# A second layer with pairs of heads on 128 partitions and its turned operator stored in runs

**Trace summary.** One profiled execution on the slowest core, in us unless ns is written; L12 is line 12 of the kernel. 1 busy time (PEld: TensorE's weight loads), 2 busy tenths in 40 slices (PEclk: granted clock), 3 DMA queues, 4 the chain that ended last, 5 costly groups with the idle time before them and its releaser, 6 DMA issues. The chain is left out here.

```text
span 7946.2 us, 193906 instructions
## 1 busy us (share of the span) xinstructions
PE 7674.3 (97%) x74372; PEld 5867.1 (74%) x74372; DVE 5891.0 (74%) x8561; ACT 4120.0 (52%) x8995; POOL 1553.4 (20%) x1298
## 2 busy tenths in 40 slices
PE   7999999999999999999988999999999999999999
PEld 5777777777777777777766787787788778778777
DVE  6878787888878787888866667667767676766675
ACT  4555555555555555555544454445445445545543
POOL 1111111111111111111112222222222222222222
PEclk9999999999999999999998999999999999999999
DMA  1110101011111101011111122112212212221221
GB/s 41 38 48 24 48 24 48 24 48 33 40 46 26 48 24 48 24 48 31 42 36 55 49 70 75 57 56 75 67 47 73 75 53 60 75 66 48 75 70 48
DMA packets 95559, 394.69 MB, mean 50 GB/s; under 512 B 14066, under 2 KB 14962, under 8 KB 88883
## 3 DMA queue, kind: packets, MB, share of 16 engines
q1 hardware_dynamic: 95026, 387.29, 17.4%
HBM read 233.09 MB, written 154.14 MB: 49 GB/s over the span
## 5 line engine op out<-in xcount | busy, mean ns | idle before, releaser
L944 DVE STREAM_TRANSPOSE t<-z 96x2784 f32<-96x2784 f32 x384 | 1168.7, 3062 | 519.1 <-PE l_bank L979 436.4
L979 PE MATMUL l_bank<-t,v 96*32 96x87 f32 x21504 | 1322.6, 366 | 16.1 <-DVE t L944 16.1
L955 PEld LDWEIGHTS l_bank<-wv,xn 96*96 96x96 f32 x14336 | 1235.2, 165 | 88.5 <-ACT v L963 45.1
L955 PE MATMUL l_bank<-wv,xn 96*96 96x96 f32 x14336 | 1271.9, 249 | 29.4 <-ACT v L963 29.4
L979 PEld LDWEIGHTS l_bank<-t,v 96*32 96x32 f32 x21504 | 1132.3, 134 | 183.9 <-issue 35.9
L358 POOL TENSOR_TENSOR prob<-prob,rtotal 128x1176 f32<-128x1176 f32 x256 | 559.1, 2184 | 3568.4 <-DVE rtotal L353 3568.4
L240 PE MATMUL l_bank<-xn,wqkv 96*128 96x392 f32 (+1 forms) x3072 | 1080.0, 498 | 45.4 <-ACT q L251 41.8
L938 ACT ACTIVATE z<-a 32x252 f32<-32x252 f32 (+1 forms) x2304 | 928.6, 403 | 372.9 <-DVE t L944 189.6
L240 PEld LDWEIGHTS l_bank<-xn,wqkv 96*128 96x128 f32 (+1 forms) x3072 | 569.5, 189 | 532.8 <-ACT q L251 61.9
L274 PE MATMUL l_bank<-wqkv,xn 96*128 96x192 f32 (+1 forms) x4096 | 781.7, 332 | 0.0
L988 ACT ACTIVATE o<-l_bank 96x435 f32<-96x435 f32 (+1 forms) x768 | 384.9, 510 | 731.3 <-PE l_bank L979 729.7
(11 more groups left out here) (96 smaller groups left out, 10378.2 us busy)
## 6 DMA issues: line engine op xcount, KB each, us to landing
rows<-x_scratch SPq DMA_DIRECT2D x512, 294.0 KB, 3.6
x<-in_x SPq DMA_DIRECT2D x32, 2352.0 KB, 13.0
x_scratch<-x SPq DMA_DIRECT2D x32, 2352.0 KB, 10.6
out<-rows SPq DMA_DIRECT2D x256, 294.0 KB, 3.0
wqkv<-in_w_qkv SPq DMA_DIRECT2D x1, 436.5 KB
wa<-in_w_a SPq DMA_DIRECT2D x1, 364.5 KB, 3.4
mask_sb<-in_mask SPq DMA_DIRECT2D x1, 196.0 KB
rel_sb<-in_rel SPq DMA_DIRECT2D x1, 147.0 KB
```

What stands on the lines that cost most here:

```text
L944: dve.transpose(t[:, hs % TSLOTS, :], z[:, hs % ZSLOTS, :]).then_inc(t_ready, 1)
L955: mm = pe.matmul(VB[kb % 2][0:CH, k * CH:(k + 1) * CH], xn[:, s, kc, f, 2 * row:2 * row + K, :].rearrange("p r x -> p (r x)"), wv[:, kc, c ...
L979: mm = pe.matmul(OB[kb][32 * h:32 * h + 32, k * TC:(k + 1) * TC], v[:, row, HD * h:HD * (h + 1)], turned[:, :, row], start=True, stop=True)
```

**Old kernel.**

- time, median of three runs: 7948.89 us (7947.73 to 7952.66)
- profiled execution: 7947.97 us; span 7946.2 us
- busy over the span: PE 97%, PEld 74%, DVE 74%, ACT 52%, POOL 20%
- the second layer, 4210 to 7946 us of the span: 3736 us, 32 images, 116.8 us each
- busy there: PE 3668.7, PEld 2936.7, DVE 2557.9, ACT 1845.8, POOL 981.2 us
- granted TensorE clock there: 1.00
- DMA there: 22% of 16 engines, 63 GB/s

**Computes.**

```python
v = x @ Wv
vp = jnp.pad(v, ((0, 0), (PAD, PAD), (PAD, PAD), (0, 0)))
patches = jnp.stack([vp[:, i:i + STRIDE * h:STRIDE, j:j + STRIDE * w:STRIDE, :] for i in range(K) for j in range(K)], axis=3)
patches = patches.reshape(Bn, h * w, KK, HEADS, HEAD_DIM)
pooled = x.reshape(Bn, h, STRIDE, w, STRIDE, C).mean(axis=(2, 4))
a = pooled.reshape(Bn, h * w, C) @ Wa + ba
a = a.reshape(Bn, h * w, HEADS, KK, KK) * SCALE
a = jax.nn.softmax(a, axis=-1)
out = jnp.einsum('bnhpq,bnqhd->bnphd', a, patches)
...
for i in range(K):
    for j in range(K):
        acc = acc.at[:, i:i + STRIDE * h:STRIDE, j:j + STRIDE * w:STRIDE, :].add(out[:, :, :, idx, :])
        idx += 1
y = acc[:, PAD:PAD + Hn, PAD:PAD + Wn, :]
return y @ Wp + bp
```

**Change tried.** The second layer is written anew. Heads are paired by parity: partitions 0 to 63 belong to one head of a pair, 64 to 127 to the other, so that the values, `z`, `t` and the product use 128 partitions. Columns are cut into four quarters of 16 words. Values are made for 64 tokens (4 x 16) by 96 channels, two tiles of 64 output rows side by side, and copied into a block-diagonal `vbd`; the product works in six units of two tiles of 64 output rows. ScalarE writes the diagonals of `z` in three kinds (even, odd, even), a kind holding one or two quarters beside each other, and VectorE turns each kind into `t`. The turned operator isn't interleaved: a transpose writes runs of 32 words, and the moving operand of the product reads one word in each 32, that is 128 bytes apart, up to 144 of them for a matmul. Neighbouring rows are accumulated in PSUM, ScalarE and VectorE copy and add the product into `y` (GpSimd only joins the edges of the quarters), and the projection runs over pairs of tiles of 64 rows with three steps of contraction. The bias of the logits goes into the matmul as a 97th row. The rows for the norms are loaded two images ahead into the place of `pooled`, window by window in pieces of 49 words, and ScalarE and VectorE norm them, while GpSimd does the pooling. The diff is cut to its core; lines that are only taken away are left out.

```diff
--- before.py
+++ after.py
...
+        NHP = HEADS // 2
...
+        EVEN_A, ODD, EVEN_B = range(3)
+        KINDS = 3
+        ORDER = [ODD, EVEN_A, EVEN_B]
+        SPREADS = [4, 6, 2]
+        BANDS = [[(0, 1, 0), (0, 2, 1)], [(1, 1, 0), (1, 2, 1), (0, 0, 1)], [(1, 0, 1)]]
+        REGION = [0, NCOL * 32, 2 * NCOL * 32 - 1]
...
+        UNITS = [((0, 0), (1, 0)), ((0, 2), (1, 2)), ((2, 0), (2, 2)),
+                 ((0, 1), (1, 1)), ((0, 3), (1, 3)), ((2, 1), (2, 3))]
...
+        STEPS = [[(m, 0, 3, 2 * m) for m in range(4)] + [(4, 0, 2, 8)],
+                 [(4, 2, 1, 0)] + [(m, 0, 3, 2 * (m - 5)) for m in range(5, 9)] + [(9, 0, 2, 8)],
+                 [(9, 2, 1, 0)] + [(m, 0, 3, 2 * (m - 10)) for m in range(10, 13)] + [(13, 0, 2, 6)]]
...
+        xn = sb("xn1", [CH, NC, QS, RAS - 1, XQ])
+        y = [sb("y0", [128, RAS, RAS]), sb("y1", [128, RAS, 32])]
+        pooled = sb("pooled", [CH + 1, NC, NJ, 64])
+        rows = pooled[0:CH, :, :, :].rearrange("p c j l -> p (c j l)")[:, 0:NC * 2 * ROW] \
+            .rearrange("p (c w r n) -> p c w r n", c=NC, w=NWIN, n=WIN)
...
+        z = sb("z", [128, KINDS, NCOL * 32])
+        t = sb("t", [128, NHP, KINDS * NCOL * 32])
+        vbd = sb("vbd1", [128, QS * NM, NHP, 2 * HD])
...
+        def spread(act, k, g, hp, par, spair, qy, s2, last, signal):
+            src = a[64 * par + 32 * (k == ODD):64 * par + 32 * (k == ODD) + 32, JQ * g:JQ * (g + 1),
+                    hp * KK * KK:(hp + 1) * KK * KK].rearrange("P j (p u v) -> P u p j v", u=K, v=K)
+            p0, p1 = (2 * K, KK) if last else (0, 2 * K)
+            n0, step = (2 * K, 2) if last else (0, 1)
+            first = z[64 * par + 32 * spair:64 * par + 32 * spair + 32, k,
+                      n0 * 32 + s2 * XQ:n0 * 32 + s2 * XQ + 1]
+            diagonal = bass.AP(first.tensor, first.offset,
+                               [[first.ap[0][0], 32], [32 * step, p1 - p0], [2 * K * 32 + 2, JQ], [1, K]])
+            act.activation(diagonal, src[:, qy, p0:p1, :, :], ACT.Copy).then_inc(signal, 1)
+        def act_spread(act, i, g, hp, k):
+            unit = 2 * NHP * i + NHP * g + hp
+            act.wait_ge(a_ready, NHP * i + hp + 1)
+            at(act, t_ready, KINDS * (unit - 1) + ORDER.index(k) + 1)
+            for last in range(2):
+                if last:
+                    act.wait_ge(z_begun[k], SPREADS[k] * (unit + 1))
+                signal = z_ready[k] if last else z_begun[k]
+                for par in range(2):
+                    for spair, qy, s2 in BANDS[k]:
+                        spread(act, k, g, hp, par, spair, qy, s2, last, signal)
+        def dve_turn(dve, i, g, hp, k):
+            unit = 2 * NHP * i + NHP * g + hp
+            dve.wait_ge(z_ready[k], SPREADS[k] * (unit + 1))
+            at(dve, o_raw, NU * UB * i + NU // 2 * UB * g - (UB if hp < 2 else 0))
+            if k == EVEN_B:
+                dve.wait_ge(t_ready, KINDS * unit + ORDER.index(ODD) + 1)
+            dve.transpose(t[:, hp, REGION[k]:REGION[k] + NCOL * 32].rearrange("p (y x b l) -> p x y b l", y=K, l=32, b=2),
+                          z[:, k, :].rearrange("p (x y b n) -> p x y b n", y=K, b=2, n=32)).then_inc(t_ready, 1)
+        def pe_values(pe, i, g):
+            if g == 0:
+                pe.wait_ge(xn_ready, NC * (i + 1))
+            for kb in range(V_BANKS):
+                if kb >= 2:
+                    pe.wait_ge(v_ready, V_BANKS * (2 * i + g) + kb - 1)
+                elif g == 0:
+                    at(pe, v_ready, V_BANKS * 2 * i - 1 + kb)
+                else:
+                    pe.wait_ge(a_centred, JP * (i + 1) - kb)
+                for n in range(VB_TILES * kb, min(VB_TILES * (kb + 1), V_TILES)):
+                    q, m, col = g + 2 * (n // NM), n % NM, (n - VB_TILES * kb) * CH
                     for kc in range(NC):
+                        for par in range(2):
+                            mm = pe.matmul(VB[kb % 2][64 * par:64 * par + 64, col:col + CH],
+                                           xn[:, kc, q, 4 * m:4 * m + 4, :].rearrange("p r x -> p (r x)"),
+                                           wv[:, kc, :].rearrange("p (h o d) -> p o h d", h=NHP, o=2)[:, par],
+                                           start=(kc == 0), stop=(kc == NC - 1))
                 mm.then_inc(v_raw, 1)
         def act_values(act, i, g, kb):
+            act.wait_ge(v_raw, V_BANKS * (2 * i + g) + kb + 1)
+            if kb == 0:
+                at(act, o_raw, NU * UB * (i - 1) + NU // 2 * UB * (g + 1))
+            n0 = V_TILES * g + VB_TILES * kb
+            n1 = min(n0 + VB_TILES, V_TILES * (g + 1))
+            for par in range(2):
+                rows64 = slice(64 * par, 64 * par + 64)
+                copy = act.activation(vbd[rows64, n0:n1, :, HD * par:HD * (par + 1)],
+                                      VB[kb % 2][rows64, 0:(n1 - n0) * CH]
+                                      .rearrange("p (n h d) -> p n h d", h=NHP, d=HD), ACT.Copy)
+            copy.then_inc(v_ready, 1)
+        def pe_unit(pe, i, u):
+            g = u // 3
+            pe.wait_ge(v_ready, V_BANKS * (2 * i + g) + (3 if u % 3 == 0 else V_BANKS))
+            pe.wait_ge(t_ready, KINDS * NHP * (2 * i + g) + (KINDS * NHP if u % 3 == 2 else 2 * KINDS))
+            for b in range(UB):
+                k = UB * u + b
+                if k < 6:
+                    pe.wait_ge(res_done, LEAD + PROJ * i - 5 + k)
+                else:
+                    pe.wait_ge(folded, ADDS * (NU * i + u - 2) + b + 1)
+                    pe.wait_ge(copied, COPIES * (NU * i + u - 2) + (b + 1 if b < 2 else COPIES))
+                for n, (m, kind, nk, slot) in enumerate(STEPS[b]):
+                    for tile, (hp, q) in enumerate(UNITS[u]):
+                        lane = kind * NCOL * 32 + 16 * (q // 2) + m
+                        first = t[:, hp, lane:lane + 1]
+                        moving = bass.AP(first.tensor, first.offset, [first.ap[0], [32, nk * NCOL]])
+                        mm = pe.matmul(OB[k % 6][64 * tile:64 * tile + 64, slot * NCOL:(slot + nk) * NCOL],
+                                       vbd[:, V_TILES * (q % 2) + NM * (q // 2) + m, hp, :], moving,
+                                       start=(n == 0), stop=True, skip_group_check=True)
                 mm.then_inc(o_raw, 1)
...
+        def act_copy(act, i, u, b):
+            dst_y, col = placed(u)
+            n = 10 if b < 2 else 8
+            act.wait_ge(o_raw, UB * (NU * i + u) + b + 1)
+            if b == 0:
+                if u == 0:
+                    past(act, proj_raw, PROJ * i)
+                elif u >= 3:
+                    act.wait_ge(yfix, YFIX * i + (3 if u < 5 else 4))
+            first = OB[(UB * u + b) % 6][:, 0:1]
+            act.activation(dst_y[:, 20 * b:20 * b + 2 * n, col:col + 16].rearrange("p (h r) x -> p h r x", r=2),
+                           bass.AP(first.tensor, first.offset, [first.ap[0], [NCOL, n], [16, 2], [1, 16]]),
+                           ACT.Copy).then_inc(copied, 1)
+            if b == 2:
+                first = OB[(UB * u + b) % 6][:, 7 * NCOL + 32:8 * NCOL]
+                act.activation(dst_y[:, H, col:col + 16], first, ACT.Copy).then_inc(copied, 1)
...
+            pe.wait_ge(y_ready, WRAPS * (i + 1))
+            for j in range(PROJ):
+                r0 = 2 * (j // 3)
+                tiles = ([(r0, 0), (r0, 1)], [(r0, 2), (r0 + 1, 2)], [(r0 + 1, 0), (r0 + 1, 1)])[j % 3]
+                if j >= 6:
+                    pe.wait_ge(res_done, LEAD + PROJ * i + j - 5)
+                for kc in range(3):
+                    for half, (row, part64) in enumerate(tiles):
+                        first = WIN * row + SHIFT + 1
+                        tokens = (slice(0, ROW), slice(0, ROW // 2), slice(ROW // 2, ROW))[kc]
+                        moving = y[min(kc, 1)][:, first:first + WIN, SHIFT + 1:]
+                        mm = pe.matmul(OB[j % 6][64 * half:64 * half + 64, tokens],
+                                       wp_sb[:, kc, 64 * part64:64 * part64 + 64],
+                                       moving.rearrange("p r (w n) -> p w r n", n=WIN),
+                                       start=(kc == 0), stop=(kc > 0), skip_group_check=True)
+                mm.then_inc(proj_raw, 1)
...
+            def load_for_norm(i, n):
+                at(sp, xn_act, NORMS * i + n - 1)
+                at(sp, xn_raw, NORMS * i + n - 1)
+                if n == 0:
+                    at(sp, a_raw, JP * i)
+                for k in range(2):
+                    sp.dma_start(rows[:, n % NC, :, WIN * k:WIN * (k + 1), :].rearrange("p w r n -> p w (r n)"),
+                                 pair_rows(x1, i, 0, CH, n // NC, n % NC, k, k + 1)
+                                 .rearrange("p k (w n) -> p (k w) n", w=NWIN)).then_inc(x_loaded[n % NC], 16)
...
+            def image(i, front, norms):
+                add(i, 0)
+                add(i, 1)
+                turn(i, 1, 0)
+                add(i, 2)
```

(253 more changed lines are left out.)

460 lines of the change are left out of this document (159 added, 301 removed).

**Forecast.** TensorE was taken as the second layer's bound: product 34, values 22, logits 12 and projection 19 make 87 us, plus 8 us of waits 95 us per image; 21.8 us x 32 saves 700 us, giving 7,250 us, range 7,020 to 7,560.

**Outcome.** The edit cost 4.8% of the run time.

The kernel became slower: 8328.58 us in the median of four runs (8324.89 to 8333.29) against 7950.77 us for the kernel before on the same chip, a ratio of 1.0475 with a 95% interval of 1.0457 to 1.0494. The profiled execution took 8324.89 us, its span is 8323.1 us. The first layer is as before. An image of the second layer, from the first matmul of unit 3 to the next image's (5996.6 to 6125.8 us), takes 129.2 us instead of 116.8.

A forecast was written before the change was run, and what follows sets the result against it.

The forecast's parts named there:

- The waits were put at 8 us: Second layer: waits between TensorE, ScalarE and VectorE, and norms holding ScalarE until rows arrive, 8 us per image.
- ScalarE was forecast at 73 us per image: Second layer: diagonal copies 44 us; with values, copies, exp and norms about 73 us, in fixed order with TensorE's banks.
- VectorE at 65: Second layer: 18 transposes of 1,536 words at 1.1 ns a word, 30 us; VectorE about 65 us.
- The product was put at 34 us: Second layer's product: 192 matmuls, each column passing in two records at 0.71 ns, 34 us per image.
- a pace per column, 0.71 ns: Product of the kernel before, three tiles, words 128 bytes apart: 0.71 ns per column, carried to the new product.
- The forecast's count of 24,192 columns: New product in the second layer: 192 matmuls with 24,192 columns per image.
- That the stride sets the pace: Product: the 128-byte stride was taken as the limit of its 0.71 ns per column, and the stride stays.
- Values 22 forecast: Second layer's values: 448 records of 96 columns, now paired, at 50 ns, 22 us per image.
- projection 19: Second layer's projection: 18,816 columns, twice at about 0.5 ns, 19 us per image.
- logits 12: Second layer's logits on TensorE: 12 us per image.
- the logits of the kernel before had hinted: Packing: logits with two 64-row tiles need 0.44 ns per column, full-width projection 0.91; such tiles run almost together.
- The way to slower that was named: Norm loads in 196-byte pieces, 12,288 per image, at 233 ns each: 179 us per image, about 9,900 us; slower 0.07.

**Why the kernel became slower than predicted.**

The forecast was a faster kernel, 7,250 us, with 95 us per image of the second layer. The main cause of the slowdown is TensorE's waits. The change did take work from TensorE, from 115.8 us per image to about 98, but TensorE, which stood for 1.3 us of a stretch of 115 us, now stands for 31.5 us of an image of 129.2 (29.8 us per image over 2000 us). With the norms from the third image on and half of ScalarE's diagonal copies left out, which TensorE feels only through its waits and its clock, the kernel took 7616.75 us, 4.2% faster than before the change, though the product was as slow as in the changed kernel. That run leaves out work that the result needs, so it shows what the waits cost and not what a whole kernel would reach; no run closed the waits with all the work in place.

The table gives TensorE's time per image, in us, from 5000 to 7000 us of each run; the number of images is that of its records, 1088 to an image.

| | changed kernel | without the norms | half of the diagonal copies | both left out |
|---|---|---|---|---|
| waits for the residuals ahead of the product's units | 15.0 | 6.1 | 14.7 | 4.6 |
| waits of the values for ScalarE's copies | 8.1 | 7.9 | 2.4 | 2.4 |
| all waits | 29.8 | 18.8 | 22.6 | 11.3 |
| work | 99.1 | 98.5 | 94.0 | 93.9 |

- **The waits were put at 8 us and measured 31.5.** This is the term that failed most; the forecast gave no working for it. The busy times behind it were about right: ScalarE was forecast at 73 us per image and has 67, VectorE at 65 and has 64. What the forecast didn't follow was the order on these engines. Norms, diagonal copies, transposes, residuals, stores and loads form one round through ScalarE, VectorE and SyncE while TensorE projects, since the norms two images ahead stand between the copies, and the residual rows have only two slots. ScalarE's diagonal copies also stand between its copies of the values, for which TensorE waits. Leaving out the norms of all images from the third on took 10.2 us from each image (8002.9 us); leaving out half of the diagonal copies took 11.5 (7961.6 us, one run); both together took 22.2 (7616.75 us). Each acts on a wait of its own, as the table shows. Putting the norms behind the residuals and copies, with nothing left out, closed the gap between the projection and the product's first unit to 3 us and opened one of 16 us ahead of the third unit, whose banks are freed behind those norms, and the time rose to 8417.8 us: the wait was moved, not shortened.
- **The product was put at 34 us and took 44.** The step that failed was to carry a pace per column, 0.71 ns, from three tiles of 32 output rows and 96 partitions side by side to two tiles of 64 rows and 128 partitions. It is 0.93 ns (114 ns for 123 columns). Which of these differences costs the pace isn't shown. The forecast's count of 24,192 columns is a little too high: 192 matmuls of the three shapes have 23,616, which is 0.8 us at its pace. That the stride sets the pace was right: with neighbouring words a record took 56 to 63 ns, 0.45 to 0.51 ns per column. This term alone is 10 us per image, but it isn't enough for the outcome: with neighbouring words the product took 26.4 us per image, less than forecast, and the kernel still took 8006.6 us, 0.7% more than before.
- **The other terms of TensorE.** Values 22 forecast and 23.8 measured, projection 19 and 18.3, logits 12 and 13.7. At a granted clock of 1.00 the values took 43 ns per record (5.16 us for 120), so the pairing worked as the logits of the kernel before had hinted. The clock adds to them. It was granted 0.99 to 1.00, the level of 2.4 GHz, in the product and values ahead of the projection and in the projection itself, up to the wait of 11.5 us behind it; 0.80 to 0.84, a mixture of 1.2 and 2.4 GHz, in the units behind that wait; and 0.58, mostly 1.2 GHz, in the last 104 records of the next values, after TensorE had stood for 1.9 and 3.8 us. Those took 73 ns each. With the waits of the values gone (half of the diagonal copies left out) the values took 19.7 us per image instead of 23.8.
- **The way to slower that was named didn't happen.** The norm loads in 196-byte pieces were priced at up to 233 ns a packet, 179 us per image. The queue of the second layer shows 484,736 packets, most of them these pieces, in 24.0% of 16 engines over 3900 us, 31 ns each on average. The norm loads cost time in another way: of the chain of waits through the largest gap, 40 us long, SyncE's issuing of them takes 14.8% and their landing 7.6%.

```profile
q1 hardware_dynamic: 484736, 218.06, 24.0%
```

- **The sum.** 87 us of work and 8 of waits were forecast, 95 us; 98 and 31.5 were measured, 129. The direction turned with the waits: with 8 us of them the same 98 us of work would have made an estimated 106 us per image, under the 116.8 of before. With norms and half of the diagonal copies left out, 93.9 us of work and 11.3 of waits made 105.2.

**What to carry to other kernels.**

A new division of work needs its waits counted as well as its work: write down, for one period, what each in-order engine does before the instruction that frees the bound engine's next buffer, and add up that round; busy shares of 50% on the helpers don't show it. An order that interleaves work for a later image between instructions that the present one waits for can put that work and its loads on the critical path. Moving it elsewhere can move the wait with it, as it did here; whether more buffers for the residual rows would have closed it wasn't tested. A pace per column holds for the packing it was read from: here two tiles that read words 128 bytes apart gained a fifth from taking turns.

**What the runs showed of the hardware.**

A stride of the moving operand takes away much of what two tiles side by side gain, as far as the nearest rows tell. With the matmuls of the two tiles in turn, a record of 123 columns on average took 114 ns where the words lie 128 bytes apart, and 56 to 63 ns with neighbouring words. With all matmuls of one tile in a bank ahead of the other's, at the same stride, a record took 142 ns; so taking turns took a fifth off. No run reads neighbouring words with one tile at a time. The nearest row is the projection of the kernel before, one tile of 96 rows that reads runs of seven words: 0.91 ns per column, against 1.15 for the strided tile and 0.45 to 0.51 for the pair with neighbouring words.

The strided records hardly felt the clock: 114 ns at a granted clock of 0.99, 114 at 0.84, 122 at 0.80. Those with neighbouring words did: 56 ns at 0.97, 63 at 0.85, 82 at 0.69 and 100 at 0.55 (the last two from the groups of 64 records behind TensorE's waits of 6.2 and 9.0 us), so that time multiplied by clock stays at 54 to 56 ns. That fits reads that set the pace at the stride rather than the array; what limits them isn't shown.

The Trainium skill, in "SBUF — State Buffer", section "Door 1: The DMA port swizzle", says that accesses which stay in one 16-byte line run at full bandwidth and each that goes to a new line pays. By that rule the strided product is the slower one, and the trace agrees: a factor of 1.8 to 2.0 for the pair of tiles.
